# Fields of a factorization layer turned by whole chunks of 128 rows in four parts, with another order of loads and weight turns

**Profiler page.** How to read it: one execution, slowest core, us unless ns; L and a number is a source line. 1 busy time by engine, 2 the same in 40 slices (tenths; PEclk the granted TensorE clock), 3 DMA queues, 4 the chain that set the end, 5 groups by cost and what they waited for, 6 DMA issues and landing times.

```text
span 734.7 us, 10748 instructions
## 1 busy us (share of the span) xinstructions
PE 699.9 (95%) x2961; PEld 507.2 (69%) x2961; DVE 573.4 (78%) x1972; ACT 349.9 (48%) x1053; POOL 419.6 (57%) x396
## 2 busy tenths in 40 slices
PE   2689999999999999999999999999999999999998
PEld 2563777676767676767777877777777777778583
DVE  3832889798989898979896298989898998989500
ACT  2150646364636464545554155555546464647302
POOL 6770367574777786867778168544535353546400
PEclk8775999999999999999999999999999999999999
DMA  7610321211230303021212102103211114000000
GB/s 201 224 29 2 90 71 46 59 47 51 56 101 3 99 8 95 12 80 27 76 30 70 35 3 69 37 5 96 58 45 53 50 46 130 1 0 1 1 0 0
DMA packets 29537, 38.75 MB, mean 53 GB/s; under 512 B 9774, under 2 KB 15043, under 8 KB 29222
## 3 DMA queue, kind: packets, MB, share of 16 engines
q1 hardware_dynamic: 23454, 31.02, 14.7%
q10 hardware_dynamic: 1672, 5.93, 2.3%
q0 software_dynamic: 4352, 1.12, 1.9%
HBM read 10.09 MB, written 0.00 MB: 14 GB/s over the span
## 4 chain that ended last, share of the span: by engine, by line
PE 81%; DVE 11%; DMA 4%; issue 1%; SPq 1%; ACT 1%; DVEq 0%; POOLq 0%; ACTq 0%
PE y_ps L387 18%; PE y_ps L389 17%; PE y_ps L388 17%; PE acc L371 14%; DVE prod L654 8%; PE z_ps L403 5%; PE g_ps L396 4%; DMA bias<-in_L_rec_b 3%; PE y_ps L489 2%; PE turn_x L354 2%; DVE x_tail L628 2%; PE y_ps L444 1%; DVE z L632 1%; PE turn_x L361 1%; SPq L259 1%
## 5 line engine op out<-in xcount | busy, mean ns | idle before, releaser
L654 DVE SCALAR_TENSOR_TENSOR prod<-y_ps,x_p,prod 128x128 f32<-128x128 f32 x1600 | 436.4, 340 | 65.2 <-PE y_ps L389 62.9
L755 ACT ACTIVATE prod<-y_ps,x_p 128x128 f32<-128x128 f32 x768 | 219.0, 368 | 282.6 <-PE y_ps L389 281.7
L387 PE MATMUL y_ps<-w_head,x_head 128*128 128x512 f32 (+1 forms) x640 | 307.8, 481 | 5.3 <-DVE prod L654 4.6
L308 POOL TENSOR_TENSOR prod<-prod 128x896 f32<-128x896 f32 x64 | 135.4, 2116 | 221.2 <-DVE prod L654 220.7
L389 PE MATMUL y_ps<-w_head,x_tail 128*128 128x512 f32 (+1 forms) x640 | 250.1, 391 | 0.0
L388 PE MATMUL y_ps<-w_tail,x_head 128*128 128x512 f32 (+1 forms) x640 | 249.5, 390 | 0.0
L387 PEld LDWEIGHTS y_ps<-w_head,x_head 128*128 128x128 f32 x640 | 120.6, 188 | 61.5 <-issue 19.5
L298 POOL DMA_INDIRECT emb<-in_tbl,idx x136 | 138.8, 1020 | 38.6 <-issue 29.4
L388 PEld LDWEIGHTS y_ps<-w_tail,x_head 128*128 128x128 f32 x640 | 121.1, 189 | 45.6 <-issue 23.3
L389 PEld LDWEIGHTS y_ps<-w_head,x_tail 128*128 128x128 f32 x640 | 120.7, 189 | 26.3
L371 PE MATMUL acc<-z_ring,w_tiles 117*128 117x512 f32 (+1 forms) x224 | 118.9, 616 | 0.0
(11 more groups left out here) (77 smaller groups left out, 304.3 us busy)
## 6 DMA issues: line engine op xcount, KB each, us to landing
rep<-x_sb SPq DMA_DIRECT2D x350, 78.0 KB
g_sum<-in_L_rec_W ACTq DMA_DIRECT2D x2, 2496.0 KB, 23.4
emb<-in_tbl,idx POOLq DMA_INDIRECT x136, 2.5
rep<-in_W_top SPq DMA_DIRECT2D x1, 768.0 KB, 4.9
z_ring<-in_L_rec_W SPq DMA_DIRECT2D x1, 760.5 KB, 13.3
rep<-in_tbl ACTq DMA_DIRECT2D x7, 78.1 KB
rep<-in_W_top SPq DMA_DIRECT2D x1, 512.0 KB, 5.5
rep<-in_tbl SPq DMA_DIRECT2D x6, 78.1 KB
```

What stands on the lines that cost most here:

```text
L308: nc.gpsimd.tensor_tensor(buf[:, 0:7], buf[:, 0:7], buf[:, 7:14], ALU.add).then_inc(pool_done, 1)
L387: pe.matmul(dst, head, wh, start=True, stop=False)
L654: nc.vector.scalar_tensor_tensor(lane, src, x0_scalar(t, j), lane, ALU.mult, ALU.add).then_inc(dve_done, 1)
L755: nc.scalar.activation(prod[:, t % 2, i], y_ps[(t * BANKS + k) % SLOTS][:, m * H:(m + 1) * H], ACT.Copy, scale=x0_scalar(t, j)).then_inc(a ...
```

**Old kernel.**

| | before |
|---|---|
| median of three runs | 738.43 us |
| the profiled execution's own time | 736.6 us |
| its span | 734.7 us |
| TensorE busy, matmuls | 699.9 us (95%) |
| VectorE busy | 573.4 us (78%) |
| ScalarE busy | 349.9 us (48%) |
| GpSimd busy | 419.6 us (57%) |
| mean granted TensorE clock | 0.972 of full |

**Computes.**

```python
e = jnp.stack([tbl_0[ids[:, 0]], ..., tbl_38[ids[:, 38]]], axis=1)      # 512 x 39 x 16

X0 = Xi = e
for W, b in [(W0, b0), (W1, b1), (W2, b2)]:                             # H = 128 each
    Wr = W.reshape(H, F0_, Fi)
    Xi = jnp.einsum('hjk,bjd,bkd->bhd', Wr, X0, Xi) + b[None, :, None]
    res.append(Xi.sum(axis=2))
z = jnp.concatenate(res, axis=1)

h = jnp.concatenate([z, dense_ctx], axis=1)
h = jnp.maximum(h @ W_top1 + b_top1, 0.0)
h = jnp.maximum(h @ W_top2 + b_top2, 0.0)
y = h @ W_top3
```

**Modification.** Fields are turned by whole chunks: four parts, each of four transposes of all 128 rows, at banks 2 and 7 of tiles 9 and 10 of the chunk ahead; for chunk 0 in four banks ahead of the tiles, copied out by ScalarE and VectorE with the 32 rows of step 0 first. `emb` has one buffer instead of two, and `x0_sb` holds a chunk's four steps instead of two. The gathers stand at other tiles. The loads are W0, small tables, W2, W1, with the constants on ScalarE's queue; W2 is turned ahead of W1, and VectorE waits for the constants after the tails of W1.

```diff
-GATHERS = [(NF, range(0)), (22, range(0, 8)), (0, range(10, 24)), (0, range(24, 38))]
+GATHERS = [(NF, range(0)), (22, range(0, 7)), (0, range(10, 23)), (0, range(26, 38))]
...
-EMB_TILE = {1: 0, 2: 2, 3: 6, 4: 10, 5: 13, 6: 17, 7: 21, 8: 25, 9: 29, 10: 33, 11: 37, 12: 42, 13: 45, 14: 49, 15: 53}
+PARTS = 4
+DPP = D // PARTS
+EMB_TILE = (-7, -7, -6, -6)
+X0P_TILE = (-5, -4, -6, -6)
 SPREAD = 5
-EMB_AT, X0P_AT = 2, 6
+LATE = 0
+EMB_AT, X0P_AT = (2, 7, 2, 7), 6
...
+def x0p_steps(t):
+    return [s for s in range(1, STEPS) if TPS * s + X0P_TILE[s % SPC] == t or TPS * s + X0P_TILE[s % SPC] < t == 0]
...
-        emb = sb("emb", [P, 2, ROWS_X0, D])
-        x0_sb = sb("x0_sb", [ROWS_X0, 2, N])
+        emb = sb("emb", [P, ROWS_X0, D])
+        x0_sb = sb("x0_sb", [ROWS_X0, SPC, N])
...
-        turns = ([("hot", a, b_) for a, b_ in hot_turns] + [("w0", a, b_) for a, b_ in w0_turns] + [("w1", a, b_) for a, b_ in w_turns]
-                 + [("w2", a, b_) for a, b_ in w_turns])
+        turns = ([("hot", a, b_) for a, b_ in hot_turns] + [("w0", a, b_) for a, b_ in w0_turns] + [("w2", a, b_) for a, b_ in w_turns]
+                 + [("w1", a, b_) for a, b_ in w_turns])
+        FIRST_LATE = len(turns) - LATE
+        def turn_bank(g):
+            return (g_ps, z2_ps)[g - FIRST_LATE] if g >= FIRST_LATE else y_ps[g % SLOTS]
...
+        NF_LOADS = [DPT] + [min(DPT, ND - DPT * t) for t in range(NT0)]
+        def x0_part(q, rows):
+            return x0_sb[:].rearrange("j s (b d) -> j d (s b)", d=D)[:, q * DPP:(q + 1) * DPP, rows]
+        def part_bank(c, q):
+            return (turn_x0, g_ps, acc0, z2_ps)[q] if c == 0 else turn_x0
...
+            sp.dma_start(w0_raw, w0).then_inc(ld_w0, 16)
             for f in SMALL[::2]:
                 sp.dma_start(*small_table(f)).then_inc(ld_small, 16)
-            sp.dma_start(w0_raw, w0).then_inc(ld_w0, 16)
-            sp.dma_start(b1_rows[:], b1.unsqueeze(0).to_broadcast([P, H])).then_inc(ld_const, 16)
-            sp.dma_start(mask[:], mask_in).then_inc(ld_const, 16)
-            for i, b_ in enumerate((b0, b1, b2)):
-                sp.dma_start(bias[:, i:i + 1], b_.rearrange("(p o) -> p o", o=1)).then_inc(ld_const, 16)
+            sp.dma_start(w2_raw, w2).then_inc(ld_w2, 16)
+            sp.dma_start(w1_raw, w1).then_inc(ld_w1, 16)
...
-                sp.wait_ge(x0_made, s + 1)
+                if s == 0:
+                    sp.wait_ge(x0_first, PARTS)
+                else:
+                    sp.wait_ge(x0_made, PARTS * (s // SPC + 1) - 1)
+                    sp.wait_ge(x0_rest, 1)
...
+            pool.wait_ge(emb_turned, PARTS)
             for f in range(GATHERS[1][0]):
                 gather(1, f)
             for t in range(TILES):
@@ -324,41 +353,45 @@
                 for c, first, last in gathers_at(t):
                     if first == 0:
-                        pool.wait_ge(emb_turned, SPC * (c - 1))
+                        pool.wait_ge(emb_turned, PARTS * c)
...
-            def turn_emb(s):
-                c, r = s // SPC, s % SPC * BS
-                if s % SPC == 0:
+            def turn_emb(c, q):
+                if q == 0:
                     pe.wait_ge(gathered_hi[c], 16 * sum(f >= WRAP for f in (BIG if c == 0 else range(NF))))
                     pe.wait_ge(small_made, len(SMALL_GROUPS))
                     pe.wait_ge(wrapped, c + 1)
-                wait(pe, x0p_made, s)
-                for d in range(D):
-                    mm = pe.transpose(turn_x0[0:ROWS_X0, d * BS:(d + 1) * BS], emb[r:r + BS, c % 2, :, d],
-                                      ident[r:r + BS, r:r + BS])
+                if c > 0:
+                    pe.wait_ge(x0_made, PARTS * c - 1 + q)
+                    pe.wait_ge(x0p_made, SPC * c)
+                for i in range(DPP):
+                    mm = pe.transpose(part_bank(c, q)[0:ROWS_X0, i * P:(i + 1) * P], emb[:, :, q * DPP + i], ident[:])
                 mm.then_inc(emb_turned, 1)
             def turn_x0p(s):
-                pe.wait_ge(x0_made, s + 1)
+                if s == 0:
+                    pe.wait_ge(x0_made, 1)
+                else:
+                    pe.wait_ge(x0_made, PARTS * (s // SPC + 1) - 1)
+                    pe.wait_ge(x0_rest, 1)
+                    pe.wait_ge(x0p_made, s)
                 for g in range(TPS):
-                    mm = pe.transpose(turn_x0[:, g * NF:(g + 1) * NF], x0_sb[0:NF, s % 2, g * P:(g + 1) * P],
+                    mm = pe.transpose(turn_x0[:, g * NF:(g + 1) * NF], x0_sb[0:NF, s % SPC, g * P:(g + 1) * P],
                                       ident[0:NF, 0:NF])
                 mm.then_inc(x0_turned, 1)
...
-            for g in range(len(turns)):
-                if g < HOT_TURNS:
-                    pe.wait_ge(hot_made, g + 1)
-                if g == HOT_TURNS:
-                    pe.wait_ge(ld_small, 16 * len(SMALL))
-                    for i in range(len(SMALL_GROUPS)):
-                        pick_rows(i)
-                    pe.wait_ge(w0_staged, 2 * ND - 1)
-                if g == HOT_TURNS + W0_TURNS:
-                    pe.wait_ge(ld_w1, 16)
-                if g == HOT_TURNS + W0_TURNS + W_TURNS:
-                    pe.wait_ge(ld_w2, 16)
+            for g in range(HOT_TURNS):
+                pe.wait_ge(hot_made, g + 1)
                 turn_weights(g)
-            pe.wait_ge(w_copied, len(turns))
-            pe.wait_ge(w_tailed, W_TURNS)
+            pe.wait_ge(w0_staged, 2 * ND - 1)
+            for g in range(HOT_TURNS, HOT_TURNS + W0_TURNS):
+                turn_weights(g)
...
+            pe.wait_ge(w0_staged, 2 * ND - 1)
+            for g in range(HOT_TURNS, HOT_TURNS + W0_TURNS):
+                turn_weights(g)
+            pe.wait_ge(ld_small, 16 * len(SMALL))
+            ahead = len(small_ps) + 1
+            for i in range(ahead):
+                pick_rows(i)
+            pe.wait_ge(ld_w2, 16)
+            first = HOT_TURNS + W0_TURNS
+            for g in range(W_TURNS):
+                turn_weights(first + g)
+                if g % 2 == 1 and ahead < len(SMALL_GROUPS):
+                    pick_rows(ahead)
+                    ahead += 1
+            pe.wait_ge(ld_w1, 16)
+            for g in range(first + W_TURNS, FIRST_LATE):
+                turn_weights(g)
...
-            turn_emb(0)
-            pe.wait_ge(x0_made, 1)
+            for q in range(PARTS):
+                turn_emb(0, q)
+            pe.wait_ge(x0_first, PARTS)
+            pe.wait_ge(w_copied, FIRST_LATE)
+            pe.wait_ge(w_tailed, W_TURNS - LATE)
             pe.wait_ge(pick_made, 2)
             for t in range(SLOTS):
                 spread_rows(t)
             turn_x0p(0)
             for t in range(NT0):
+                if t == 0:
+                    pe.wait_ge(x0_rest, 1)
                 l0_product(0, t)
                 if SLOTS + t <= SPREAD:
                     spread_rows(SLOTS + t)
-            turn_emb(1)
+            pe.wait_ge(w_copied, len(turns))
+            pe.wait_ge(w_tailed, W_TURNS)
...
-                    for s_, tile in EMB_TILE.items():
-                        if tile == t and k == EMB_AT and s_ > 1:
-                            turn_emb(s_)
-                        if tile == t and k == X0P_AT:
+                    c = t // TPC + 1
+                    for q in range(PARTS):
+                        if c < CH and (t - TPC * c, k) == (EMB_TILE[q], EMB_AT[q]):
+                            turn_emb(c, q)
+                    if k == X0P_AT:
+                        for s_ in x0p_steps(t):
...
-            dve.wait_ge(ld_const, 16 * 5)
-            nc.vector.tensor_scalar(bias16[:], bias[:, 0:3:2], float(D), None, ALU.mult).then_inc(consts_made, 1)
-            for q in range(2):
-                for g in range(TPS):
-                    nc.vector.tensor_copy(x0_blk[:, q, g, NF, :], mask[:]).then_inc(consts_made, 1)
...
+            dve.wait_ge(ld_const, 16 * 5)
+            nc.vector.tensor_scalar(bias16[:], bias[:, 0:3:2], float(D), None, ALU.mult).then_inc(consts_made, 1)
+            for q in range(2):
+                for g in range(TPS):
+                    nc.vector.tensor_copy(x0_blk[:, q, g, NF, :], mask[:]).then_inc(consts_made, 1)
+            def copy_rows(q, rows, made):
+                nc.vector.tensor_copy(x0_part(q, rows), part_bank(0, q)[0:ROWS_X0, :].rearrange(
+                    "j (d r) -> j d r", r=P)[:, :, rows]).then_inc(made, 1)
+            for q in (2, 3):
+                dve.wait_ge(emb_turned, q + 1)
+                copy_rows(q, slice(0, BS), x0_first)
+            copy_rows(2, slice(BS, P), x0_rest)
...
-            act.dma_start(w1_raw, w1).then_inc(ld_w1, 16)
-            act.dma_start(w2_raw, w2).then_inc(ld_w2, 16)
+            act.dma_start(b1_rows[:], b1.unsqueeze(0).to_broadcast([P, H])).then_inc(ld_const, 16)
+            act.dma_start(mask[:], mask_in).then_inc(ld_const, 16)
+            for i, b_ in enumerate((b0, b1, b2)):
```

(93 more changed lines are left out.)

**Effect.** The kernel now needs 3.5% less time.

| | before | after |
|---|---|---|
| median | 738.32 us (735.42 to 739.54, 4 runs) | 711.63 us (707.19 to 715.67, 4 runs) |
| the profiled execution's own time | 736.6 us | 715.6 us |
| its span | 734.7 us | 713.8 us |

The ratio is 0.9653, with a 95% interval from 0.9612 to 0.9695: faster. The four executions after lie in two pairs, 707.2 and 707.7 us with a mean granted clock of 0.990 and 0.998, and 715.6 and 715.7 us with 0.976 and 0.978.

A forecast was written before the change was run, and what follows sets the result against it. It took the first 74 us, without tiles, and then a TensorE busy nearly all the time as bounds. 738.4 - 8 - 4.5 - 1.5 = 724, drawn to 721 us by the clock's chance; 8 in 10 between 709 and 730.

The forecast's parts named there:

- An earlier start by the order of loads: Start, before the tiles: constants on the other queue and waited for later, W0 first, w2 before w1; net gain about 8 us.
- the landing of W1: Start: w1 lands last, near 28 us, its ten turns take 0.7 us each, so fields could turn near 37 to 39.
- The other half of this term: Start: sixteen turns of a whole chunk replace sixteen of 32 rows, taking 2.6 us instead of 1.01.
- The tiles: Tiles: fourteen field turns, 13.2 us, become twelve parts, 7.7 us; saves 5.5 us, of which VectorE may keep 1.
- The wait for gathered rows: Tiles, at 310.72 us: the 2.28 us wait should go as gathers end a tile earlier; 1.5 us of gain.
- The clock: Spreading and first layer's products: 22 us at 0.50 would take 11 at full speed; four chances in ten, drawing 724 to 721.
- The strongest way to slower: Chunk turns: GpSimd or ScalarE holds up each, 5 us in three chunks, start gains nothing; 744 us; chance of slower 0.04.

**Why the prediction was right in direction and range, and short in its sum.**

The main cause of the outcome is the turning of fields by whole chunks. With it and the gathers' new tiles, the order of loads and weight turns as before, the kernel took 714.84 us against 737.79 us for the kernel before; no run separates the gathers' tiles from the turns. The new order alone gave 733.05 us, and both together 711.63 us against 738.32. On top of the chunk turns the order is worth about 6 us: the quickest executions took 713.6 us without it and 707.2 with it. The gain came by two ways, and one of them is not fewer instructions but the granted clock. The forecast was 721 us, in a range of 709 to 730.

- **An earlier start by the order of loads: about 8 us net forecast, 6.1 found.** The field turns began 6.3 us earlier (41.51 instead of 47.84 us), not the 9 to 11 expected. The step that missed was the landing of W1, forecast as the last load near 28 us. It was W2 that landed at 28.1 us; W1 landed at 34.2, and ScalarE copied its first block at 35.62, behind the blocks of W2. VectorE would hardly have been ready sooner: the small tables, which both kernels' first picks waited for, were there at 22.0 us (21.3 before), and their rows kept VectorE busy until 35.3 us. Loading W0 first moved its staging from 20.7 to 8.6 us, and VectorE then only waited, 11.2 us, for the tables' rows. The late constants, from which the forecast started, had held VectorE up for 1.2 us: its first w1 tail ran at 36.47 us before and at 36.15 after. So nearly all of the 6.3 us is that W2's turns no longer stand behind W1's, as the rows have it; no run moved the constants alone. The other half of this term erred the other way: the sixteen larger turns and their copies took 2.4 us to the spreading against 2.1, 0.3 more and not 1.6, as most of the copying stands behind the spreading.
- **The tiles: 4.5 us forecast, about 12 found.** This is the term that was mis-sized most. The part of four turns was priced at 0.64 us, from a group of weight turns that began after a pause; in a row, four parts took 0.62, 0.44, 0.44 and 0.45 us. And the forecast used lengths in the chain as costs. By the lengths of whole steps, a 32-row turn cost 1.1 us, more than its own 0.94, and a set of four parts cost 1.1 us too, below their 1.8: two of the four are placed at bank 7, and by the shortfall some of their time must be hidden in a wait for VectorE, which is worked out from the sums and was not tested by moving a part. Fourteen turns against three sets are 12.1 us. The time from the first to the last tail of x1 shrank from 582.7 to 569.8 us, and to 569.7 with the order of loads and weight turns left as it was.
- **The wait for gathered rows: 1.5 us forecast, 1.5 found.** The step with it took 39.3 us among steps of 37.8, and no such wait is in the chain after. The new order alone, with the old gathers, took 42.7 us for that step: its wait was 2.3 us instead of 1.4, as the gather took 3.21 us to land instead of 2.28, and the clock fell to 0.50 for 6.8 us behind it. Why this gather was slower, the runs don't show.
- **The clock: left open at four chances in ten, and drawn in for 3 us; it brought 9.9.** Spreading and the first layer's first products took 12.6 us at clock 1.00 instead of 22.5 at 0.50, the higher and the lower of its two levels (2.4 and 1.2 GHz). The reason given, fewer gaps before it, is what the runs show. The kernel before, with 18 useless turns put into TensorE's pauses, took 728.45 us instead of 737.79, and the same stretch took 12.6 us. The kernel after, with ScalarE's copies made later so that TensorE stood still from 40 to 42 us, fell to 0.50 again, took 717.80 us, and lost 7.1 us up to the first tail of x1 for a delay of 0.6, of which the next step gave 2.3 back. The order of loads alone leaves the pauses and the low clock (20.8 us for the stretch). The chunk turns shorten a pause from 1.1 to 0.5 us, because the turns into four banks go on while other engines copy the first, where a single bank had to be copied whole before the spreading. Ahead of and behind the field turns TensorE stood still for 1.5 and 1.1 us in the kernel before, 1.7 and 1.1 with the new order alone, and 2.3 and 0.5 with the later copies, and the clock fell in all three; for 1.0 and 0.5 us in the kernel after and 1.5 and 0.5 with the old order of loads, and it held. Each of these is one profiled execution.
- The Trainium skill, page "TensorE: Matmul & The Clock Gate", section "What's actually happening", says that the array is throttled by default and that activity releases it. That the clock held where the pauses were filled with work agrees with it. In the kernel before the release came late: the clock stood at 0.50 for some 20 us, from 50.3 to 70.8, while TensorE was busy without a pause.
- **The end: not in the forecast, and it takes back 8 us in some executions.** In the profiled execution the clock fell to 0.50 from 664 to 681 us, which the profiled execution before doesn't have. Two of four executions after took about 715.6 us and two about 707.4. Filling the pause of 0.8 us ahead of it left one of four at 715.5, so the pause isn't shown to be the cause. The same stretch of 17 us at 0.50 stands near the end of the profile of the kernel with chunk turns and the old order of loads. The cause stays open.
- **The strongest way to slower**, GpSimd or ScalarE holding up each chunk's turns, did not come: no wait of a field turn in the tiles is in TensorE's waits after, and the step with four parts is 37.8 us long.

The sum by what was measured, in the profiled executions: 6.3 - 0.3 + 9.9 for the start, 12.9 for the tiles, -8.0 for the end, 20.9 us in all with rounding. The range, 709 to 730 us, held in part by luck. The clock's gain was in it as a chance, but the time between the first and the last tail of x1 shrank by 12.9 us against 6.0 in the sum, and the fall at the end, which wasn't forecast, took about as much back in half of the executions: the quicker two, at 707.2 and 707.7 us, lie below the range.

**What to carry to other kernels.**

Ahead of a long run of TensorE work at the start, look at the granted clock and at what TensorE did just before it: pauses of 1 to 2 us there cost several times their length here, though not each pause did: behind one of 1.4 us in the tiles of the kernel before the clock stayed at 1.00. Turning in several banks, or even useless turns, can be worth more than a shorter chain. Price a small instruction on a busy engine by the length of whole steps with and without it, since its own length leaves out what it costs its neighbours and what waits hide. A step that got longer behind a wait may hold a fall of the clock beside the wait, so look at both before giving the whole length to the wait.

**What the runs showed of the hardware.**

- After short pauses the clock stayed low for 14 to 20 us of full work in several stretches: 50.3 to 70.8 us before, 44.6 to 61.7 with the new order alone, 47.4 to 61.0 with the later copies, and 17 us near the end in three of the profiles with chunk turns (663.8 to 680.9 in the kernel after). Elsewhere it came back in 3 to 7 us: behind the pause at 56.5 to 58.1 us of the kernel after it was low from 59.6 to 63.0, among the denser matmuls of the tiles. All of the long stretches were mostly runs of float32 matmuls of 512 columns; that this is the reason was not tested.
- Like pauses did not end alike. Behind a wait of 1.4 us for a gather the clock stayed at 1.00 in the kernel before; behind the same wait of 1.5 us, with the pauses of the start filled, it was at 0.50 from 305.8 to 309.2 us.
- Sixteen turns of 32 rows took 0.94 us and four turns of 128 rows 0.44 us: 59 ns against 110 ns each, so four times the rows for less than twice the time. The Trainium skill, page "TensorE: Matmul & The Clock Gate", section "Wait — 56ns, not 53.3ns?", has a cost of about 62 ns per matmul in one decode setting as the bound for small ones; 59 ns is 3 ns below it, and no run here shows which setting was on.
- Issuing a gather took GpSimd 0.94 us and 0.30 us to the next one in the kernel before, with its pauses filled, and with the new order alone. The last gather of chunk 2 landed 2.28, 2.45 and 3.21 us after its issue in these three; TensorE waited 1.4, 1.5 and 2.3 us for it, and the step was 1.5, 3.0 and 4.9 us longer than its neighbours, as the clock fell behind the wait in the last two.
